# Separate instruction orders for the first five and the last four steps of a software-pipelined language-model tower

## The diff under test

The parts themselves, their waits and their tiles are unchanged, and so is the order in steps 2 to 29. Steps -3 to 1 (`FILL`) and 30 to 33 (`DRAIN`) get tables of their own for each engine, in which every entry names its part and its batch. The preparation of the weights becomes entries of those tables. Cut to the entries around the passages where the order differs most:

```diff
+        FILL = {
+            "pe": placed(
...
+                "c_head20@0 c_head21@0 c_head22@0 c_head23@0 h_eT@1 c_int3@0 c_head24@0 c_head25@0 c_head26@0 "
+                "c_head27@0 c_head28@0 c_head29@0 c_head30@0 c_head31@0 h_proj0@1 h_proj1@1 h_proj2@1 h_proj3@1 "
+                "h_q@1 h_gates@1 h_carry@1 h_back@1 h_ex@1 c_hoT@0 h_k@1 w_late@0 t_y0@0 c_us0@1 t_y1@0 c_us1@1 "
...
+            "dve": placed(
...
+                "c_u6@0 h_eT@1 c_den@0 h_proj0@1 c_hm@0 h_proj1@1 c_norm@0 h_proj2@1 h_proj3@1 h_st@1 h_fi@1 "
+                "c_gate@0 h_q@1 h_F@1 h_m@1 h_dcin@1 h_G@1 h_ex@1 late_rest@0 t_y0@0 c_p0@1 c_u0@1 c_u1@1 t_y1@0 "
...
+            "pool": placed(
...
+                "c_bd2@0 c_bd3@0 c_mask3@0 c_bd4@0 c_bd5@0 c_bd6@0 c_bd7@0 g_rows@2 c_norm@0 c_gain@0 h_st@1 h_vh@1 "
...
+        DRAIN = {
+            "pe": placed(
...
+                "x_exp10@30 x_exp11@30 x_exp12@30 x_sec4@30 x_sec5@30 x_exp13@30 t_xnT@31 x_exp14@30 x_exp15@30 "
+                "f_enc0@31 f_enc1@31 f_enc2@31 f_enc3@31 x_sec6@30 f_s2c@31 x_sec7@30 f_route@31 f_logit@31 "
+                "x_c2s0@30 x_c2s1@30 x_c2s2@30 x_c2s3@30 f_gT@31 x_dec0@30 x_dec1@30 x_exp0@31 x_exp1@31 x_sec0@31 "
+                "x_exp2@31 x_exp3@31 x_exp4@31 x_exp5@31 x_sec1@31 x_exp6@31 x_exp7@31 x_sec2@31 x_exp8@31 "
+                "x_exp9@31 x_sec3@31 x_exp10@31 x_exp11@31 x_sec4@31 x_exp12@31 x_exp13@31 x_sec5@31 x_exp14@31 "
+                "x_exp15@31 x_sec6@31 x_sec7@31 x_c2s0@31 x_c2s1@31 x_c2s2@31 x_c2s3@31 x_dec0@31 x_dec1@31"),
+            "dve": placed(
...
+                "c_gate@31 f_top@30 f_gate@30 f_gT@30 x_dec0@29 x_dec1@29 l_st@29 x_exp0@30 x_exp1@30 l_norm@29 "
+                "x_exp2@30 x_exp3@30 x_exp4@30 x_exp5@30 x_exp6@30 x_exp7@30 l_sum@29 x_exp8@30 x_exp9@30 t_y0@31 "
+                "t_y1@31 x_exp10@30 t_st@31 x_exp11@30 x_exp12@30 t_xn@31 x_exp13@30 t_xnT0@31 t_xnT1@31 x_exp14@30 "
+                "x_exp15@30 f_s2c@31 x_out@30 f_top@31 f_gate@31 f_gT@31 x_dec0@30 x_dec1@30 x_exp0@31 x_exp1@31 "
+                "l_st@30 x_exp2@31 x_exp3@31 x_exp4@31 x_exp5@31 x_exp6@31 x_exp7@31 x_exp8@31 x_exp9@31 x_exp10@31 "
+                "x_exp11@31 x_exp12@31 x_exp13@31 x_exp14@31 x_exp15@31 x_out@31 l_norm@30 l_sum@30 x_dec0@31 "
+                "x_dec1@31 l_st@31 l_norm@31 l_sum@31"),
...
+        def run_placed(table, parts):
+
+            for part, *arg, b in table:
+                parts[part](b, b % 2, b // 2, *arg)
+
+        def run_step(name, parts, step):
 
             for part, *arg in ORDER[name]:
-                n = AHEAD[part[0]]
-                if not (isinstance(b, int) and not 0 <= b + n < NB):
-                    parts[part](b + n, (u + n) % 2, half + (u + n) // 2, *arg)
-
-        def run_all(name, eng, parts, first=-3, last=NB + 2):
-
-            for b in range(first, last):
-                run_step(name, parts, b, b % 2, b // 2)
+                b = step + AHEAD[part[0]]
+                if b < NB:
+                    parts[part](b, b % 2, b // 2, *arg)
+
+        def run_all(name, parts):
+
+            run_placed(FILL[name], parts)
+            for step in range(2, NB - 2):
+                run_step(name, parts, step)
+            run_placed(DRAIN[name], parts)
...
-            run_all("pe", pe, parts, -3, -1)
-            late_sums()
-            run_all("pe", pe, parts, -1, 0)
-            pe.wait_ge(late, LATE)
-            run_all("pe", pe, parts, 0)
+            def w_late(b, u, half):
+                pe.wait_ge(late, LATE)
+
+            parts.update({"late_sums": late_sums, "w_late": w_late})
+            run_all("pe", parts)
```

More of the change, by code:

```diff
@@ L315, in tower, with placed @@
         }
-        def run_step(name, parts, b, u, half):
-            for part, *arg in ORDER[name]:
-                n = AHEAD[part[0]]
-                if not (isinstance(b, int) and not 0 <= b + n < NB):
-                    parts[part](b + n, (u + n) % 2, half + (u + n) // 2, *arg)
-        def run_all(name, eng, parts, first=-3, last=NB + 2):
-            for b in range(first, last):
-                run_step(name, parts, b, b % 2, b // 2)
+        def placed(names):
+            return [(*order(n.split("@")[0])[0], int(n.split("@")[1])) for n in names.split()]
+        FILL = {
+            "pe": placed(
[23 rows of a table added]
+            "dve": placed(
[12 rows of a table added]
+            "act": placed(
[11 rows of a table added]
+            "pool": placed(
[6 rows of a table added]
+            "sync": placed(
+                "h_dw@0 h_gd@0 w_experts@0 c_gw0@0 c_dr@0 c_gw1@0 h_gd@1 c_gw0@1 h_dw@1 c_gw1@1 c_dr@1 f_gs@0 "
+                "f_gates@0 h_gd@2 c_gw0@2 h_dw@2 c_dr@2 c_gw1@2 f_gs@1 f_gates@1 h_gd@3 h_dw@3"),
+        }
+        DRAIN = {
+            "pe": placed(
[17 rows of a table added]
+            "dve": placed(
[11 rows of a table added]
+            "act": placed(
[5 rows of a table added]
+            "pool": placed(
+                "l_st@28 c_mask0@31 c_mask1@31 c_mask2@31 c_qd@31 c_bd1@31 l_gain@28 c_bd2@31 c_bd3@31 c_bd4@31 "
+                "c_mask3@31 c_bd5@31 c_bd6@31 c_bd7@31 t_st@30 c_norm@31 c_gain@31 l_st@29 l_gain@29 t_st@31 "
+                "l_st@30 l_gain@30 l_st@31 l_gain@31"),
+            "sync": placed(
+                "c_gw0@31 c_gw1@31 c_dr@31 f_gs@30 l_store@28 f_gates@30 l_store@29 f_gs@31 f_gates@31 l_store@30 "
+                "l_store@31"),
+        }
+        def run_placed(table, parts):
+            for part, *arg, b in table:
+                parts[part](b, b % 2, b // 2, *arg)
+        def run_step(name, parts, step):
+            for part, *arg in ORDER[name]:
+                b = step + AHEAD[part[0]]
[6 more added lines that the diff above has]
+            run_placed(DRAIN[name], parts)
         NLOADS = 27
@@ L420, in _, with w_experts @@
             parts = {"h_gd": h_gd, "h_dw": h_dw, "c_dr": c_dr, "c_gw": c_gw, "f_gs": f_gs, "f_gates": f_gates, "l_store": l_store}
-            run_all("sync", sp_, parts, -3, -1)
-            sp_.wait_ge(late, LATE1)
-            run_all("sync", sp_, parts, -1)
+            def w_experts(b, u, half):
+                sp_.wait_ge(late, LATE1)
+            parts.update({"w_experts": w_experts})
+            run_all("sync", parts)
             for u in range(2):
@@ L543, in _, with w_mixed @@
                                    "c_norm": c_norm, "c_gain": c_gain, "t_st": t_st, "l_st": l_st, "l_gain": l_gain}
-            run_all("pool", pool, parts, -3, -1)
-            pool.wait_ge(mixed, 6)
-            run_all("pool", pool, parts, -1)
+            def w_mixed(b, u, half):
+                pool.wait_ge(mixed, 6)
+            parts.update({"w_mixed": w_mixed})
+            run_all("pool", parts)
         @block.scalar
@@ L669, in _, with w_loaded @@
                                  "x_out": x_out, "x_c2s": x_c2s, "x_dec": x_dec}
[L670 to L674, removed]
+            def w_loaded(b, u, half):
+                act.wait_ge(loaded, LOADED)
+            def w_late(b, u, half):
+                act.wait_ge(late, LATE)
+            parts.update({"w_loaded": w_loaded, "w_late": w_late})
+            run_all("act", parts)
         @block.vector
@@ L739, in _, with late_experts @@
             dve.wait_ge(prep, CONSTS)
-            def late_experts():
+            def late_experts(b, u, half):
                 dve.wait_ge(loaded, LOADED)
@@ L753, in late_experts, with late_rest @@
                 dve.tensor_copy(mixbb[:], X[3][:, D:2 * D]).then_inc(mixed, 1)
-            def late_rest():
+            def late_rest(b, u, half):
                 dve.tensor_scalar(encb[:], encb[:], 0.5, None, ALU.mult).then_inc(late, 1)
@@ L1081, in _, with w_loaded @@
                                  "x_exp": x_exp, "x_dec": x_dec, "l_st": l_st, "l_norm": l_norm, "l_sum": l_sum}
[L1082 to L1086, removed]
+            def w_loaded(b, u, half):
+                dve.wait_ge(loaded, LOADED)
+            parts.update({"w_loaded": w_loaded, "late_experts": late_experts, "late_rest": late_rest})
+            run_all("dve", parts)
         @block.tensor
@@ L1106, in _, with late_sums @@
             pe.wait_ge(prep, CONSTS)
-            def late_sums():
+            def late_sums(b, u, half):
                 pe.wait_ge(loaded, LOADED)
```

## The computation

```python
ids = hash_ids(x)                        # from each token and the one before
h = (emb_weight[ids] @ proj_weight.T) * scale            # 512 x 256
# mLSTM: 8 heads, gates i and f soft-capped, running maximum m over time
h = h + (sigmoid(xn @ Wog.T) * layernorm(mlstm(q, k, v, i, f))) @ Wout.T   # xn = layernorm(h)
# experts: 8, of which 2 are gated in per token
spikes = sigmoid(layernorm(h) @ enc_W + enc_b)           # 512 x 512
cont = spikes @ s2c_W + s2c_b                            # 512 x 64
logits = tanh(cont @ rW1 + rb1) @ rW2 + rb2;  gates = top2_of_softmax(logits)
y = sum_e gates[e] * (relu(cont @ We1[e] + be1[e]) @ We2[e] + be2[e])
dec = sigmoid(sigmoid(y @ c2s_W + c2s_b) @ dec_W + dec_b)
out = h + layernorm(dec)
```

## The kernel as it stood

| | |
|---|---|
| time, median of 3 | 2156.17 us (2153.93 to 2156.70) |
| profiled execution: its own time | 2137.11 us |
| profiled execution: span, granted TensorE clock | 2135.3 us, 0.977 |
| TensorE matmuls busy | 2015.1 us, 94% of the span |
| VectorE busy | 1626.8 us, 76% |
| GpSimd busy | 1248.6 us, 58% |
| ScalarE busy | 916.2 us, 43% |

### One profiled run, no edit

How to read it: one execution, slowest core, us unless ns; L and a number is a source line. 1 busy time by engine, 2 the same in 40 slices (tenths; PEclk the granted TensorE clock), 3 DMA queues, 4 the chain that set the end, 5 groups by cost and what they waited for, 6 DMA issues and landing times.

```text
span 2135.3 us, 41303 instructions
## 1 busy us (share of the span) xinstructions
PE 2015.1 (94%) x13989; PEld 1344.2 (63%) x13989; DVE 1626.8 (76%) x4696; ACT 916.2 (43%) x2497; POOL 1248.6 (58%) x1230
## 2 busy tenths in 40 slices
PE   5579999999999999999999999999999999999986
PEld 3456666667666666666666666666666666666542
DVE  4567888778888877787878788887778878777654
ACT  1344444454444444444444444444444444444310
POOL 4655566655656675565666566567656566754412
PEclk7689999999999999999999999999999999999997
DMA  4111222222112222211222221222221122222110
GB/s 123 45 63 34 66 85 85 85 76 75 55 52 85 85 86 75 75 52 55 85 85 86 75 71 40 72 85 86 75 85 61 39 82 86 85 76 76 55 50 20
DMA packets 78274, 151.26 MB, mean 71 GB/s; under 512 B 11624, under 2 KB 62576, under 8 KB 73840
## 3 DMA queue, kind: packets, MB, share of 16 engines
q1 hardware_dynamic: 73968, 140.22, 20.7%
q0 software_dynamic: 4096, 8.40, 1.4%
HBM read 122.38 MB, written 26.21 MB: 70 GB/s over the span
## 4 chain that ended last, share of the span: by engine, by line
PE 69%; DVE 8%; POOL 7%; issue 6%; DMA 5%; ACT 5%; SPq 1%; POOLq 0%; DVEq 0%; ACTq 0%
PE Y L1317 9%; PE Y L1301 6%; PE X L276 6%; PE X L278 6%; PE X L277 6%; PE X L1261 5%; PE X L1220 4%; PE Y L1289 4%; PE X L1237 4%; ACT hid L658 3%; PE Y L1290 3%; DMA W<-gd 3%; PE X L1210 3%; POOL cbd L510 3%; POOL z L537 2%
## 5 line engine op out<-in xcount | busy, mean ns | idle before, releaser
L1039 DVE SCALAR_TENSOR_TENSOR hid<-Y,be1n,gb 128x512 f32<-128x512 f32 x512 | 361.8, 742 | 54.3 <-PE Y L1290 50.8
L616 ACT ACTIVATE W<-W,acol 128x64 f32<-128x64 f32 x1024 | 255.0, 334 | 176.7 <-POOL W L497 161.2
L1301 PE MATMUL Y<-hid,we 128*64 128x512 f32 x1024 | 262.6, 612 | 0.0
L1317 PE MATMUL Y<-decw,hid 128*128 128x256 f32 x1024 | 237.5, 385 | 5.0 <-ACT hid L658 1.5
L1289 PE MATMUL Y<-conth,we 128*128 128x512 f32 x512 | 233.3, 456 | 7.2 <-DVE hid L1039 6.2
L517 POOL TENSOR_TENSOR rs<-vareps,mhalf 128x4 f32<-128x4 f32 x32 | 32.3, 1010 | 312.7 <-DVE vareps L932 312.7
L1317 PEld LDWEIGHTS Y<-decw,hid 128*128 128x128 f32 x1024 | 189.4, 190 | 38.0 <-ACT hid L658 14.2
L497 POOL TENSOR_TENSOR W<-W,future 128x512 f32<-128x512 f32 x128 | 161.8, 1275 | 79.8 <-DMA W<-gd 79.7
L454 POOL DMA_INDIRECT e<-in_emb,idxs x128 | 172.7, 1349 | 58.4 <-issue 31.0
L1290 PE MATMUL Y<-contl,we 128*128 128x512 f32 x512 | 203.6, 398 | 0.0
L510 POOL TENSOR_TENSOR cbd<-cst,blockmask 128x264 f32<-128x264 f32 x224 | 192.8, 884 | 13.7 <-DVE cst L890 13.1
(11 more groups left out here) (242 smaller groups left out, 4556.1 us busy)
## 6 DMA issues: line engine op xcount, KB each, us to landing
gb<-gs SPq DMA_DIRECT2D x32, 2048.0 KB, 7.3
W<-gd SPq DMA_DIRECT2D x128, 256.0 KB, 3.7
out<-z SPq DMA_DIRECT2D x32, 512.0 KB, 3.0
gdec<-dec SPq DMA_DIRECT2D x32, 256.0 KB, 3.2
decT<-gdec SPq DMA_DIRECT2D x32, 256.0 KB, 4.1
e<-in_emb,idxs POOLq DMA_INDIRECT x128
W<-in_we SPq DMA_DIRECT2D x2, 512.0 KB
gb<-in_wall SPq DMA_DIRECT2D x1, 784.0 KB
```

The source lines that it names most:

```text
L616: ins = act.activation(W[:, c, h * L:(h + 1) * L], W[:, c, h * L:(h + 1) * L], ACT.Exp, bias=acol[:, c, h:h + 1], scale=-1.0)
L1039: dve.scalar_tensor_tensor(out=hid[:, ch % 4, :], in0=Y[ch % 2][:], scalar=be1n[:, ch:ch + 1], in1=gb[:, ch // 2, :], op0=ALU.max, op1=ALU ...
L1301: mm(Y[2][x:x + M, :], we2[:, ch, :], hid[:, ch % 4, :], start=ch == 1, stop=j == NCH // 2 - 1).then_inc(w2_t.sem, 1)
L1317: ins = mm(Y[j][:, c * D:(c + 1) * D], hid[:, k, t:t + P], decw[:, k, :], start=k == 0, stop=k == 3)
```

## Expected

TensorE, full in the steady steps, was taken as the bound, with only idling and half clock at the ends movable. Start 5 us plus end 6.5 us gave 11.5 us: 2156.2 becomes 2144.7 us, range 2133 to 2155.

## On the chip

New time over old: 0.9899, so faster.

| | before | after |
|---|---|---|
| time, median | 2156.33 us (2153.93 to 2156.70) | 2134.28 us (2132.24 to 2135.53) |
| ratio, 95% interval | | 0.9899 (0.9882 to 0.9916) |
| profiled execution: time, span | 2137.11, 2135.3 us | 2132.24, 2130.4 us |
| granted TensorE clock | 0.977 | 0.979 |

The kernel is 22.1 us faster. So the traces are compared stretch by stretch, between marks that every kernel has: the start of TensorE on the chunked mLSTM of batch 0, called its heads here (`c_us0@0`), the start of the projections of batch 1, the start of `t_y0@0`, and the second decoder add (`x_dec1` on VectorE) of batches 0, 29, 30 and 31.

The account below looks back on a forecast made before the run.

Parts of the forecast that it names:

- the last store: Batch 31's first decoder add must wait until z is stored; 8.00 us of slack slightly overfilled, charged 1.5 us.
- The start, 5 us forecast: First steps: `h_k` filling a 4.6 us wait, `h_eT` and `c_us0` going earlier, together estimated at 5 us gained.
- the windows that the forecast used: TensorE from 72 to 110 us and 122 to 155 us: 24 us of idling, mostly a dependent chain keeping its order.
- `h_k` moved into the wait for the weights' preparation: At the start, `h_k` taken from ahead of the carry into a 4.6 us wait; part of the 5 us.
- `c_us0` going ahead: At the start, `c_us0` issued earlier, as is `h_eT`; part of the 5 us, no size of its own.
- The end, 6.5 us forecast: Last steps: 8 us gained from idle and clock, less 1.5 us for the store, net 6.5 us.
- Idle of TensorE: At the end, waits of 2.55 us behind statistics, counted whole, and 2.00 us behind l_sum and t_y, counted half: 2.5 + 1.
- The clock: At the end, lower-clock matmuls after both idles lose about 5.2 and 1.7 us; two thirds counted as regained, 4.5 us.
- The steady steps: Between the two ends TensorE is full and nothing changes.
- The way to the other side: Fill entry awaiting a late tile holds its queue, 4 us lost; end loses 2.5 more: 2162 us; slower 0.06.

Follow-up runs that it names:

- the new start alone: Kernel before with the new tables for steps -3 to 1 only, old order from step 2 to the end; ratio 0.9947, 11.4 us of 2156.
- the new end alone: Kernel before with the new tables (`DRAIN`) in place of steps 30 to 33 only, old order up to step 29; ratio 0.9948, 11.2 us of 2156.

## Looking back

### Why the prediction was right in direction and range, and half the size

**The main cause.** The 22 us come from the two ends in about equal parts, and within their intervals of some 0.2% the gains add: the new start alone ran at 0.9947 of the time before (11.4 us), the new end alone at 0.9948 (11.2 us), both together at 0.9899. In both, TensorE stands still less behind work that others could do later. On the means of eight traced executions (of the two kernels and of mixtures of their orders) the start is 10.2 us shorter from TensorE's first work on batch 0's mLSTM on, of which 7.9 us is TensorE's idle time, and the two last steps with matmuls are 10.2 us shorter, of which 5.5 us is idle time. The rest, 2.3 and 4.7 us, is shorter busy time: in the last step the same 110 matmuls ran at a granted clock of 0.95 or 1.00 instead of 0.87.

The forecast was 2144.7 us, 11.5 us faster, from 5 us at the start and 6.5 us at the end; 2134.28 us was measured, inside its range of 2133 to 2155 and near its lower bound. The direction was right, and so was the mechanism at the end; both terms were too small, the start's by most, and the 1.5 us charged for the last store were not there.

**The start, 5 us forecast, 9.5 in the traces' means, 11.4 timed.** (The 9.5 us are at the second decoder add of batch 0, 217.4 us before and 207.9 after; 0.8 of the 10.2 is lost to a later beginning.) The forecast said that the idling from 72 us on is a dependent chain through VectorE and GpSimd that keeps its order. That part was right: from the first projection of batch 1 to the first output projection of batch 0 the chain took 28.49 us before and 28.11 after. What failed was the look at what stands ahead of it. The chain does not begin until TensorE is through with the mLSTM of batch 0 (its heads), and that stretch, 21.63 us with TensorE busy for 14.45, lay ahead of the windows that the forecast used, but for its last 2.8 us. The new tables made it 15.03 us long, and the whole chain moved forward with it. On the means of three traces with the old entries up to there and four with the new ones, the first output projection of batch 0 started at 102.0 and at 97.5 us: 4.5 us. With these entries new and everything else old, the kernel ran at 0.9964 of the time before.

How the heads got shorter is shown by what stands ahead of that product which needs GpSimd's first block matrix. In the old order TensorE first takes the next chunk's score products (`c_us1@0`), which wait until VectorE has multiplied the first chunk's scores by W, and GpSimd masks the second half of W ahead of the block matrix. The timeline before:

```profile
57.03 0.46 PE L1195 MATMUL X<-wv,kg 64*64 64x132 f32 x8 [3.01 <-DVE W L878]
...
57.44 1.27 POOL L497 TENSOR_TENSOR W<-W,future 128x512 f32<-128x512 f32 x1 [0.99 <-DMA W<-gd]
...
58.66 2.86 POOL L510 TENSOR_TENSOR cbd<-cst,blockmask 128x264 f32<-128x264 f32 x4
...
59.46 1.15 PE L1210 MATMUL X<-cbd,qd 128*64 128x264 f32 x4 [1.54 <-POOL cbd L510]
```

and after, where the block matrix comes first on GpSimd, its product first on TensorE, and the clock is at its full level (granted 1.00 from 56.2 to 58 us, against 0.50 from 59.4 to 61 before; 0.67 us for the same four instead of 1.15):

```profile
55.50 0.74 POOL L631 TENSOR_TENSOR cbd<-cst,blockmask 128x264 f32<-128x264 f32 x1
56.20 1.27 POOL L618 TENSOR_TENSOR W<-W,future 128x512 f32<-128x512 f32 x1
56.29 0.67 PE L1336 MATMUL X<-cbd,qd 128*64 128x264 f32 x4 [1.96 <-POOL cbd L631]
...
57.49 0.46 PE L1321 MATMUL X<-wv,kg 64*64 64x132 f32 x8
```

The wait for the block matrix is no shorter; what is gone is the 3.01 us one. In these two traces the idle time of the heads fell from 7.2 to 4.5 us and the busy time by 3.9 us. The busy part is partly luck: in the three other traces with the new order of the heads the granted clock was 0.80 and TensorE was busy for 13.3 to 13.4 us, no less than with the old order at 0.83 and 0.84 (12.8 us), and the heads took 16.9 to 17.1 us. On the means, old against new, the heads took 21.1 and 16.5 us, with 7.7 and 3.9 us of it idle. So here it is the idle time that the new order saves.

With only GpSimd's masks and block matrices of batch 0 put back in the new kernel, TensorE waited 5.9 us for that matrix, the projections of batch 1 started at 74.31 us instead of 68.48, and the kernel ran at 0.9947 instead of 0.9899. The Trainium skill says under Trainium Architecture — The Big Picture, Inside one NeuronCore, that every engine has its own instruction stream and that they meet only through semaphores; by that rule a mask that waits for a transfer holds the block matrix behind it, and TensorE behind that. The trace of that run agrees: 0.86 us of waiting for the transfer and 1.26 us of masking stand directly ahead of the block matrix, inside TensorE's 5.9 us. How much of the gain is GpSimd's new order and how much TensorE's is open, as the old order of GpSimd was only run with TensorE's new one.

The other 5.2 us of the start lie in steps 0 and 1: 115.4 us on the mean of three traces with the old start, 110.2 on that of three with the new one, and 114.84 us where the earlier entries were new and these old. Of the 5.2 us, 4.1 are idle time of TensorE (11.7 us before, 7.6 after). The forecast had named two things there, `h_k` moved into the wait for the weights' preparation (that wait fell from 4.6 to 1.4 us, 3.2 us) and `c_us0` going ahead; which entries carry the rest, and what the earlier `h_eT` (the transposes of the next batch's embedding rows) gives by itself, no run took apart.

**The end, 6.5 us forecast, 8.8 in the changed kernel's trace, 10.2 in the traces' means, 11.2 timed.** The waits and the clock were as told, the store was not. Term by term:
- Idle of TensorE. Its waits for VectorE's expert evictions (VectorE reads an expert's product out, so that TensorE can use it and write there again) fell from 6.2 us in seven waits, the longest 2.5, to 1.3 us in three, the longest 0.6, counted from the second decoder add of batch 29 on. The two last steps had 7.40 and 6.49 us of it before (54.20 less 46.80, 39.87 less 33.38) and have 4.85 and 4.04 after: 5.0 us less, where 3.5 had been counted.
- The clock. The rest of the difference is shorter busy time, 0.9 and 2.9 us, together 3.8, where 4.5 had been counted. The first 0.9 is a lower bound for the same work, as eight transposes of batch 31 (`c_hoT`) now fall into that step instead of the one before it. The granted clock rose from 0.97 to 1.00 and from 0.87 to 0.95. In the two other traces with the whole new end it was 1.00 in the last step too: TensorE was busy for 29.0 us instead of 33.38, and the step took 32.8 and 32.9 us. So at full clock the same 110 matmuls save 4.3 us, where the forecast had put the price of 0.87 at 5.2.
- The store. It was charged with 1.5 us and cost nothing. The first decoder add of batch 31 did wait for it, until 2113.92 us, but the second add waits for TensorE's last decoder matmul, which ended at 2114.81 us, and started right behind it, at 2114.85; in the two other traces with the norm moved it was the same, with 0.2 us between them. The forecast had taken the first add's 8.00 us as the limit; what counted was the second, 3.5 us later.

With `l_st`, `l_norm` and `l_sum` of batch 30 put back to their old places in the new kernel, the last step went from 34.55 to 38.65 us (39.87 before), and the kernel ran at 0.9932 instead of 0.9899: these three entries carry about 4 of the last step's 5 us, and 6 of 7 against the two traces at full clock. The 3.5 us of the step before are not from them, as it stayed at 50.7 us; within it, no run separates the places of `l_sum` and `t_y` from the closer `x_sec`.

Of the clock, the Trainium skill (TensorE: Matmul & The Clock Gate, What's actually happening) says that half rate is the default and activity releases it. The traces agree: before, TensorE stood 2.55 us behind the norm's statistics at 2081.9 us, and the expert matmul after it took 0.79 us, at a granted clock of 0.50 from 2084.4 to 2090 us; the like one at 2097.52 us, behind 0.19 us of idle, took 0.50, at a granted 1.00 from 2097 to 2103 us.

**The steady steps** were said to stay, and nothing shows that they did not. Steps 2 to 30 varied from 1807.9 to 1822.9 us over eight executions, and steps 2 to 29, which have one order in all of them, from 1748.5 to 1763.9; the kernel before itself had 1807.9 and 1822.7 for steps 2 to 30. That is why the two profiled spans, 2135.3 and 2130.4 us, show only a quarter of the gain.

**The way to the other side**, a new entry that waits for a late tile and holds its engine, did not come about in the new tables. The run with GpSimd's masks put back shows what it costs where it does: 0.9947 of the time before instead of 0.9899.

### What to carry to other kernels

At the ends of a software pipeline a queue order made for the steady state makes engines wait for things that are not urgent there; look at each chain's start as well as at its length, since a chain of fixed length moves as a whole when what stands ahead of it ends earlier. A short piece that releases TensorE (a block matrix, an expert eviction) belongs ahead of a piece that waits for a transfer or serves only a store. When the ends are at stake, compare traces between marks, not by their spans: the 29 steps between the ends differed by up to 15 us from one execution to another, more than either end gained.

### What the hardware showed that was not expected

- Eight executions took 1807.9 to 1822.9 us for steps 2 to 30 (0.8%), and 1748.5 to 1763.9 for steps 2 to 29, whose order is the same in all, at a granted clock of 0.99 to 1.00 in the steady windows of both kernels' first traces. The time that GpSimd stood waiting for W (gate rows read back from DRAM) over the whole kernel went with it: 79.7 us in the fastest, 84.8 in the next, 89 to 96 in the other six. The median landing of W was 3.7 us in the fastest and 3.9 in the whole change. Whether the slower landings are the cause, and what makes them slower, no run tested.
- The clock at which a stretch runs varied between executions of one order: the heads of batch 0 with the new order took 15.03 us in one trace at a granted 1.00, and 16.9 to 17.1 us in the three others at 0.80; the last step with the new order took 34.55 us at 0.95 and 32.8 and 32.9 us at 1.00. What decides which of them an execution gets, no run here shows.
